# A selective scan block: causal filter and step sizes in one stage, and one drive tile in eight made on VectorE

**Profile.** How to read it: one execution, slowest core, us unless ns; L and a number is a source line. 1 busy time by engine, 2 the same in 40 slices (tenths; PEclk the granted TensorE clock), 3 DMA queues, 4 the chain that set the end, 5 groups by cost and what they waited for, 6 DMA issues and landing times. The chain is left out here.

```text
span 9133.6 us, 99111 instructions
## 1 busy us (share of the span) xinstructions
PE 5511.6 (60%) x22734; PEld 3442.0 (38%) x22734; DVE 5304.2 (58%) x10463; ACT 4537.0 (50%) x11966; POOL 4809.8 (53%) x4571
## 2 busy tenths in 40 slices
PE   4665555555555555555556565554478985665757
PEld 4433333333333333333333333322235432462644
DVE  3454554555555555545555555555527886887962
ACT  1444444544444454444445444444452664895940
POOL 1555555655556565555556565555500884481830
PEclk9877777878788788777777787777799997896977
DMA  6565666666666666655566666666640001131234
GB/s 167 168 194 169 180 181 180 189 179 191 180 190 186 182 194 189 182 172 177 169 182 192 181 198 182 183 185 196 180 157 27 28 28 38 57 107 68 99 134 149
DMA packets 587069, 1413.87 MB, mean 155 GB/s; under 512 B 93923, under 2 KB 258032, under 8 KB 581616
## 3 DMA queue, kind: packets, MB, share of 16 engines
q0 software_dynamic: 308224, 1006.95, 37.7%
q1 hardware_dynamic: 276210, 398.68, 13.7%
q10 hardware_dynamic: 2304, 4.20, 0.1%
HBM read 1323.03 MB, written 85.86 MB: 154 GB/s over the span
## 5 line engine op out<-in xcount | busy, mean ns | idle before, releaser
L641 POOL DMA_INDIRECT st_corners<-corner_table,df_rows x3840 | 3648.5, 950 | 2809.2 <-DVE df_rows L695 1562.2
L868 PE MATMUL df_turn_ps<-main_ident,df_sampled 128*128 128x128 f32 x3840 | 729.2, 322 | 2667.4 <-ACT df_turned L961 1353.0
L879 PE MATMUL df_acc_ps<-df_turned,df_tapw 128*128 128x512 f32 x3840 | 2100.3, 675 | 90.0 <-issue 43.3
L682 DVE TENSOR_TENSOR st_corners<-st_corners,df_part_ps 128x512 f32<-128x512 f32 x960 | 660.6, 688 | 2550.4 <-ACT df_part_ps L953 1969.4
L961 ACT ACTIVATE df_turned<-df_turn_ps 128x512 f32<-128x512 f32 x962 | 562.8, 585 | 2512.6 <-remote 2049.8
L868 PEld LDWEIGHTS df_turn_ps<-main_ident,df_sampled 128*128 128x128 f32 x3840 | 515.3, 164 | 3412.8 <-issue 1857.5
L953 ACT ACTIVATE df_part_ps<-st_corners,df_share 128x128 f32<-128x128 f32 x3840 | 1191.2, 356 | 401.6 <-DVE df_sampled L687 236.7
L953 ACT ACTIVATE st_corners<-st_corners,df_share 128x128 f32<-128x128 f32 x3840 | 1218.9, 391 | 43.1 <-DMA st_corners<-corner_table,df_rows 24.7
L856 PE MATMUL df_conv_ps<-st_ow,df_patch 128*128 128x147 f32 (+1 forms) x6272 | 1150.8, 338 | 26.9 <-issue 26.9
L856 PEld LDWEIGHTS df_conv_ps<-st_ow,df_patch 128*128 128x128 f32 x6272 | 1048.7, 230 | 35.0 <-issue 34.2
L879 PEld LDWEIGHTS df_acc_ps<-df_turned,df_tapw 128*128 128x128 f32 x3840 | 783.8, 223 | 707.7 <-issue 634.5
(11 more groups left out here) (319 smaller groups left out, 5537.7 us busy)
## 6 DMA issues: line engine op xcount, KB each, us to landing
df_tapw<-in_tap_w_dram SPq DMA_DIRECT2D x962, 128.0 KB
sc_c_row<-c SPq DMA_DIRECT2D x128, 512.0 KB, 3.7
st_corners<-corner_table,df_rows POOLq DMA_INDIRECT x3840
y_b<-df_y SPq DMA_DIRECT2D x128, 256.0 KB, 2.7
f_y_in<-y_b SPq DMA_DIRECT2D x128, 256.0 KB, 4.1
l1f_w<-in_w_dram SPq DMA_DIRECT2D x32, 1024.0 KB, 6.9
corner_table<-st_corners SPq DMA_DIRECT2D x16, 1024.0 KB
u<-dw_u SPq DMA_DIRECT2D x64, 256.0 KB, 2.1
```

Source lines behind the costliest of these rows:

```text
L641: nc.gpsimd.indirect_dma_start(corners[slot][:, j].rearrange("p v c -> p (v c)"), None, table, bass.IndirectOffsetOnAxis(ap=rows[slot][:, ...
L682: nc.vector.tensor_tensor(left, left, part_ps[:, :, 0, :], ALU.add).then_inc(paired, 1)
L868: t = nc.tensor.transpose(turn_ps[pair][:, j * TILE:(j + 1) * TILE], sampled[pair][:, j, :], ident[:])
L879: m = nc.tensor.matmul(acc_ps[:, h, :], tapw[pair][:, h * P:(h + 1) * P], turned_sb[pair][:], start=first, stop=last, skip_group_check=not ...
```

**Starting point.**

| what | value |
|---|---|
| median of 3 runs | 9125.77 us (9112.52 to 9134.54) |
| the profiled execution | 9135.6 us, of which its span 9133.6 us |
| busy in the span | PE 60%, DVE 58%, POOL 53%, ACT 50% |
| first element: causal and step_sizes | 7712.20 to 7859.9 us of the span |
| first element: scan | 7859.9 to some 8208 us |
| second element: causal to scan | 8262.06 to some 8757 us |

**Reference program.**

```python
x = lax.conv_general_dilated(x, conv1d_w, (1,), [(DC - 1, 0)], ..., feature_group_count=DI)   # causal, DC = 4 taps
x = silu(x + conv1d_b[None, :, None])
x_dbl = jnp.einsum('ed,bdl->bel', x_proj_w, x)
dt_lo, Bm, Cm = x_dbl[:, :DTR], x_dbl[:, DTR:DTR + DS], x_dbl[:, DTR + DS:]
delta = jnp.einsum('dr,brl->bdl', dt_proj_w, dt_lo)
delta = jax.nn.softplus(delta + dt_proj_b[None, :, None])
A = -jnp.exp(A_log)
dA = jnp.exp(jnp.einsum('bdl,dn->lbdn', delta, A))
dBu = jnp.einsum('bdl,bnl,bdl->lbdn', delta, Bm, x)
def step(s, inp):
    a, bu, c = inp
    s = a * s + bu
    return (s, jnp.einsum('bdn,bn->bd', s, c))
```

**Change tried.**

`causal` and `step_sizes` become one stage, `filter_and_steps`. u is loaded in quarters of 1024 columns, both halves of a quarter together, the first quarter ahead of the small weights; DVE filters quarter by quarter, both halves in turn; ACT puts silu on quarter 0, does the first two chunks of the step sizes, then silu on quarters 1 to 3, and goes on in its old order. PE's projection waits for the silus of its quarter. `ss_poly` moves from SBUF to PSUM. du = delta x moves from DVE to POOL. In `scan`, ACT makes 7 of the 8 product tiles and DVE the eighth, after the step's second scan, two steps ahead.

```diff
-def causal(nc, tag, d, b, u_dram, conv1_sb, xs_sb):
...
-def step_sizes(nc, tag, d, b, ident, xs_sb, delta_sb, dut_sb, bt_sb, c_dram):
+def filter_and_steps(nc, tag, d, b, ident, u_dram, conv1_sb, xs_sb, delta_sb, dut_sb, bt_sb, c_dram):
...
-        poly = [sb(f"poly{h}", [P, SPAN]) for h in range(HALVES)]
+        poly = [pb(f"poly{h}", [P, SPAN]) for h in range(HALVES)]
...
         def _(sp):
+            def load_u(q):
+                for h in range(HALVES):
+                    sp.dma_start(u[h][:, CONV1 - 1 + q * LP:CONV1 - 1 + (q + 1) * LP],
+                                 u_dram[h, b, :, q * LP:(q + 1) * LP]).then_inc(u_loaded[q], 16)
+
+            load_u(0)
+            sp.dma_start(conv_b[:], d["conv1_b"]).then_inc(loaded, 16)
             sp.dma_start(xproj[:], d["xproj"]).then_inc(loaded, 16)
             sp.dma_start(dtproj[BC:, :], d["dtproj"]).then_inc(loaded, 16)
             sp.dma_start(bias[:], d["dt_b"]).then_inc(loaded, 16)
+            for q in range(1, PARTS):
+                load_u(q)
...
             def project(c):
                 if c >= 1:
                     pe.wait_ge(kept, c)
+                pe.wait_ge(active, HALVES * (c * SPAN // LP + 1))
...
+            def silu(q):
+                for h in range(HALVES):
+                    act.wait_ge(tapped, (q + 1) * CONV1 * HALVES - HALVES + h + 1)
+                    part = xs_sb[:, h, q * LP:(q + 1) * LP]
+                    nc.scalar.activation(part, part, ACT.Silu, bias=conv_b[:, h:h + 1]).then_inc(active, 1)
...
+            silu(0)
             keep_low(0)
             soften(0)
             keep_low(1)
             soften(1)
+            for q in range(1, PARTS):
+                silu(q)
...
+            for q in range(PARTS):
+                dve.wait_ge(u_loaded[q], 16 * HALVES)
+                for k in range(CONV1):
+                    for h in both:
...
-                if c >= 2:
-                    dve.wait_ge(turned, 2 * (c - 1))
-                for h in both:
-                    dve.wait_ge(stepped, HALVES * c + h + 1)
-                    v.tensor_tensor(du[s][:, h, :], delta_sb[:, h, cols(c)], xs_sb[:, h, cols(c)],
-                                    ALU.mult).then_inc(driven, 1)
...
+        @block.gpsimd
+        def _(pool):
+            for c in range(GPB):
                 if c >= 2:
+                    pool.wait_ge(turned, 2 * (c - 1))
+                for h in range(HALVES):
+                    pool.wait_ge(stepped, HALVES * c + h + 1)
+                    nc.gpsimd.tensor_tensor(du[c % 2][:, h, :], delta_sb[:, h, cols(c)], xs_sb[:, h, cols(c)],
+                                            ALU.mult).then_inc(driven, 1)
...
 def scan(...):
+    LAST = TPC - 1
...
-                for j in range(TPC):
+                for j in range(LAST):
                     t = ch * TPC + j
                     nc.scalar.activation(product[s][:, j, :], dut_sb[:, t, :], ACT.Copy,
                                          scale=bt_sb[:, t, bass.ds(n, 1)]).then_inc(multiplied, 1)
...
+            def multiply(ch, n, s):
+                t = ch * TPC + LAST
+                v.tensor_scalar(product[s][:, LAST, :], dut_sb[:, t, :], bt_sb[:, t, bass.ds(n, 1)], None,
+                                ALU.mult).then_inc(multiplied_v, 1)
...
+                if not isinstance(n, int) or n + 2 < STATES:
+                    multiply(ch, n + 2, s)
+                elif ch + 1 < CHUNKS:
+                    multiply(ch + 1, n + 2 - STATES, s)
...
-                    pe.wait_ge(multiplied, (k + 1) * TPC)
+                    pe.wait_ge(multiplied, (k + 1) * LAST)
+                    pe.wait_ge(multiplied_v, k + 1)
```

More of the change, by code:

```diff
@@ L2171, in step_sizes @@
     BC = 2 * STATES
+    PARTS = 4
+    LP = L // PARTS
     with ExitStack() as ctx:
         sb, pb, sem = tools(nc, ctx, tag)
+        u = [sb(f"u{h}", [P, CONV1 - 1 + L]) for h in range(HALVES)]
+        conv_b = sb("conv_b", [P, HALVES])
         xproj = sb("xproj", [P, HALVES, BC + DT_RANK])
@@ L2188, in step_sizes @@
         bt_ps = pb("bt_ps", [P, TILES // B, STATES])
+        u_loaded = [sem(f"u_loaded{q}") for q in range(PARTS)]
+        cleared = sem("cleared")
+        tapped = sem("tapped")
+        active = sem("active")
         loaded = sem("loaded")
@@ L2319, in _ @@
             v.memset(one[:], 1.0).then_inc(one_set, 1)
+            for h in both:
+                v.memset(u[h][:, 0:CONV1 - 1], 0.0).then_inc(cleared, 1)
+            dve.wait_ge(cleared, HALVES)
+            n = 0
+            for q in range(PARTS):
+                dve.wait_ge(u_loaded[q], 16 * HALVES)
+                for k in range(CONV1):
+                    for h in both:
+                        src = u[h][:, q * LP + k:q * LP + k + LP]
+                        dst = xs_sb[:, h, q * LP:(q + 1) * LP]
+                        w = conv1_sb[:, h, b, k:k + 1]
+                        if k == 0:
+                            ins = v.tensor_scalar(dst, src, w, None, ALU.mult)
+                        else:
+                            dve.wait_ge(tapped, n - HALVES + 1)
+                            ins = v.scalar_tensor_tensor(out=dst, in0=src, scalar=w, in1=dst, op0=ALU.mult, op1=ALU.add)
+                        ins.then_inc(tapped, 1)
+                        n += 1
             for c in range(GPB):
@@ L2340, in _ @@
                                            in1=poly[h][:], op0=ALU.max, op1=ALU.add).then_inc(stepped, 1)
[L2341 to L2348 removed]
+                own.settle()
+            dve.wait_ge(stepped, HALVES * GPB)
+        @block.gpsimd
+        def _(pool):
+            for c in range(GPB):
+                if c >= 2:
+                    pool.wait_ge(turned, 2 * (c - 1))
[3 more added lines that the diff above has]
+                                            ALU.mult).then_inc(driven, 1)
+            pool.wait_ge(driven, HALVES * GPB)
 CHUNK = 1024
@@ L2487, in advance @@
                         keep_y(ch - 1, h)
+                if not isinstance(n, int) or n + 2 < STATES:
+                    multiply(ch, n + 2, s)
+                elif ch + 1 < CHUNKS:
+                    multiply(ch + 1, n + 2 - STATES, s)
+            for s in range(2):
+                multiply(0, s, s)
             for ch in range(CHUNKS):
```

59 lines of the change are left out of this document (7 added, 52 removed).

**Outcome.** New time over old: 0.9919, so faster.

The changed kernel takes 9074.9 us (median of 20 runs), the kernel before 9141.1 in the same comparison: a ratio of 0.9919, 95% interval 0.9897 to 0.9941, so some 74 us less (54 to 94; the medians alone differ by 66). 63 were forecast. The time of 9063 that I gave was 12 low, for it counted from a median of 9125.8 for the kernel before, which is 15 higher in this comparison.

The account below looks back on a forecast made before the run. Load, then VectorE bound the filter, a ScalarE-TensorE ring the step sizes, ScalarE the scan. Savings of 40 us (merged stage) and 23 (scan) make 63, from 9126 to 9063; range 9032 to 9098.

Parts of the forecast that it names:

- The filter hides the first two chunks of ScalarE: Merged stage: ScalarE's first two chunks run under the 34.0 us filter, hiding 12.32 us of waiting at the first alone.
- The cover of the silus: Merged stage: ScalarE's silus end at 49, 4 us ahead of need; without that cover they would cost up to 7.7.
- From there the old ring goes on: Step sizes: after chunk 2 starts at 60.6, five more periods of 10.46 us put chunk 7 at 113.0.
- 10.72 without DVE: Step sizes: ScalarE's and TensorE's chain between copies is 10.72 us already without VectorE; argued against a shorter period.
- the ring opens: Step sizes rival: with du gone, VectorE's 9.2 us sets the period, 12.6 us more saved, 9050; chance 0.07.
- du on GpSimd: Step sizes: two products of 1.27 us on GpSimd end 0.8 us later than VectorE's 1.29 had them.
- The polynomial in PSUM: Step sizes: opening multiplies take 0.69 us each, 0.5 more for a chunk; nothing for the eight multiply-adds.
- The scan's ring: Scan: GpSimd's read, VectorE's held multiply and a scan close a ring of 4.95 us a step (4.88 to 5.14).
- The boundaries: Scan: each of 3 chunk boundaries costs its 2.64 us in full, 7.9 for an element.
- The rival with GpSimd keeping the hand-over: Scan: VectorE's multiply waits for both GpSimd reads, next scan ending at 7.3 us; time 9343; chance 0.12.
- No hold: Scan rival: VectorE's multiply is not held, ScalarE sets 4.86 us a step, scan saves 35, 9051; chance 0.12.
- the tile for nothing: Scan rival: VectorE with multiply, address work and hold ends at the old 5.26 us, so 9086; chance 0.05.

Follow-up runs that it names:

- e15: Changed kernel with all eight silus ahead of the first two chunks, quartered load kept; stages 134.3 and 135.8 us.
- e14: Changed kernel with four projected-row buffers, ScalarE's next copy ahead of exp and ln, and the scan's multiply between the scans with an unused PSUM operand; ratio 0.9923.
- e11: Changed kernel with du back on VectorE, behind each chunk; stages 125.1 and 125.4 us.
- e10: Changed kernel with the polynomial's tiles back in SBUF, du still on GpSimd; stages 137.8 us.
- e5: Changed kernel with GpSimd's scan reads cut to half the columns, zeros for the rest; steps 4.86 us, boundaries 7.21, scan 312.9.
- e3: Changed kernel with VectorE's multiply moved between the two scans of a step; ratio 0.9938.
- e4: Changed kernel with two product tiles in eight on VectorE, six on ScalarE; steps 7.30 us, ratio 1.0258.
- e2: Kernel before with the new scan alone, one tile in eight on VectorE; ratio 0.9974.

**Why the prediction was right, point by point.**

*The load* was taken as 5.5 us and took 5.8 and 6.0 to the first filter row. *The filter hides the first two chunks of ScalarE*: the first polynomial at 39.8 and 40.0 (39.5 forecast). *The cover of the silus*: they end at 7775.92, 48.3 us after the load (49), and ScalarE then waited 4.15 us for TensorE's transposes (4). *Chunk 2* starts at 60.2 (60.6). All of this followed the working, and `e15` shows its main term.

*"From there the old ring goes on"* is the step that was off. Chunk 7 starts at 110.2 and 110.8, not at 113.0: five periods at 10.0 and not at 10.46, so the stage took 124.5 and 125.1 where I had 127.4, and the two stages gave 44 us where I had 40. The reason I gave, that the period stays because ScalarE's and TensorE's work is unchanged, is wrong: in `e14` the same work goes through in 9.04, with more buffers and with the wait for the widening hidden under exp and ln (no run has the new order without the buffers). In the changed kernel ScalarE waits for TensorE's widening behind its own copy, and the clock sets that wait. The rows I had read hold both sizes. Behind the copy at 7818.54 the widening took 3.78 us at a granted clock of 0.51, and the next copy came 10.72 later; behind the one at 7829.26 it took 1.98 at 1.00, and the next came 9.28 later. So the "10.72 without DVE" is the slow form; a fast one was held up by VectorE's own 10.0 us, and goes through in 9.28 now that du has left VectorE. The rival "the ring opens" described these chunks, about half. Some of the 4 us is chance: how often the widening meets the lower clock differs from run to run, and with the same stage code other elements took up to 127.1, against the 127.4 forecast.

*du on GpSimd* was costed at 0.8 us later for VectorE's 1.29 spared; `e11` shows that the two cancel, as far as a single execution tells. (The sum of the parts given there is 50.6, not 50.8; the product ended 50.9 us after the load.) *The polynomial in PSUM* was priced rightly (1.28 for the opening pair, forecast twice 0.69), but I did not see what it guards against (`e10`).

*The scan's ring* was worked out as 4.95 and is 4.93; `e5` shows that GpSimd's read closes it. *The boundaries* were mis-sized: 4.95 + 2.64 = 7.59 forecast, 8.30 measured. I let the multiply wait 0.2 us there too, where it waits 1.51 with a read that starts late. Three boundaries at 0.7 make 2 us for each element; the scans gave 21 us where I had 23.

*The rival with GpSimd keeping the hand-over* did not happen in the changed kernel: no step but the boundaries is above 5.7. (In one step of each element of `e3` the multiply came late and waited for a whole read.) `e4` shows that its mechanism is real and its price of 7.3 right, one instruction further on. *No hold* and *the tile for nothing* are refuted by the rows of `e5` and `e2`.

44 + 21 = 65 by the rows, 74 (54 to 94) by the times, 63 forecast: two errors of 4 and 2 us in opposite directions, so part of the closeness is luck.

**What to carry to other kernels.**

Before work is moved to an idle VectorE or GpSimd, look at where each instruction's operands lie: with one of VectorE's two streams in PSUM the two engines ran side by side, with all of them in SBUF either could shut out the other, for 2.4 us (`e4`) or for a whole chunk (`e10`). One short instruction between two of GpSimd's reads can cost next to nothing (0.07 us a step by `e5`) while a second costs a full read, so a split like one tile in eight is tried at two as well before more is built on it. When a ring's period is kept "because its work is unchanged", look for the wait inside it, and for what sets its length: here more buffers and another order brought some 10 us down to 9.04 without taking any work away.

**What the hardware did that I had not expected.**

VectorE's back-to-back instructions kept GpSimd's product waiting for 10.2 us, though GpSimd's back-to-back reads let one VectorE multiply in between (0.41 us, in nearly every step). Both engines' rows follow each other without idle time in these places; what makes one give way and the other not stays open. The carry copies of one column from SBUF to SBUF took 0.12 us while GpSimd was reading, unheld, where a multiply of 256 columns at the same place was held.
